# Masking attention weights on TensorE: a bf16 mask added to turned gaps, and the exponential at the PSUM eviction

**Profiler page.** The page is one execution under the profiler, slowest core; times in us unless marked ns, Lnnn a source line. Parts: engine busy times, 40 slices in busy tenths (PEclk is TensorE's granted clock), DMA queues, the critical chain, the costliest instruction groups (busy, mean ns, idle before and its releaser), DMA issues. The chain is left out here.

```text
span 5994.1 us, 82729 instructions
## 1 busy us (share of the span) xinstructions
PE 3890.3 (65%) x20996; PEld 1970.1 (33%) x20996; DVE 3918.8 (65%) x16193; ACT 3127.3 (52%) x5068; POOL 1664.4 (28%) x999
## 2 busy tenths in 40 slices
PE   6498885765276527655365676567526655665999
PEld 5344442333033313332133233233313332332444
DVE  2233225887788778877788788788868886884000
ACT  1011113785378537856386687478627865873000
POOL 0000002442144224423243344244314433441000
PEclk8799885565556655665566566556655665666999
DMA  2301010000000000000000000000000000002111
GB/s 90 134 29 43 36 43 23 4 4 17 2 5 4 17 2 4 4 17 4 2 4 14 8 4 4 17 5 4 13 6 5 4 13 8 4 4 86 71 71 59
DMA packets 84896, 133.13 MB, mean 22 GB/s; under 512 B 24749, under 2 KB 63297, under 8 KB 79714
## 3 DMA queue, kind: packets, MB, share of 16 engines
q1 hardware_dynamic: 53478, 80.75, 3.9%
q10 hardware_dynamic: 30876, 46.65, 2.1%
HBM read 82.53 MB, written 44.83 MB: 21 GB/s over the span
## 5 line engine op out<-in xcount | busy, mean ns | idle before, releaser
L855 POOL TENSOR_TENSOR near<-side,gap 128x512 f32<-128x512 fp8e4 (+14 forms) x480 | 1070.3, 2248 | 2186.8 <-DVE prob L1203 1930.8
L1000 ACT ACTIVATE junk<-gap,thr 128x512 fp8e4<-128x512 f32 (+14 forms) x960 | 1202.6, 1253 | 301.1 <-DVE thr L1102 258.7
L885 PE MATMUL at_ps_s<-at_kt,at_qt 32*128 32x512 f32 (+3 forms) x2560 | 998.1, 915 | 425.4 <-DVE gap L1065 383.5
L917 PE MATMUL at_ps_o<-pt,v_sb 128*32 128x128 f32 x8704 | 601.5, 360 | 727.0 <-ACT pt L984 720.8
L1117 DVE MAX8 cand<-near 128x8 f32<-128x128 f32 (+20 forms) x5280 | 931.8, 252 | 89.1 <-POOL near L855 82.5
L905 PE MATMUL at_ps_t<-at_id_sb,prob 128*128 128x128 f32 x4352 | 960.7, 373 | 0.0
L1065 DVE TENSOR_SCALAR_CACHE_REDUCE gap<-at_ps_s 128x1024 f32<-128x1024 f32 (+7 forms) x768 | 670.5, 910 | 310.1 <-PE at_ps_s L892 202.5
L1000 ACT ACTIVATE side<-gap,thr 128x512 fp8e4<-128x512 f32 (+14 forms) x480 | 600.4, 1251 | 456.5 <-DVE thr L1107 444.1
L841 POOL TENSOR_SCALAR gap<-gap,row_max 128x1792 f32<-128x1792 f32 (+15 forms) x512 | 594.1, 1177 | 673.1 <-DVE row_max L1072 371.1
L905 PEld LDWEIGHTS at_ps_t<-at_id_sb,prob 128*128 128x128 f32 x4352 | 682.6, 191 | 262.4 <-issue 231.8
L984 ACT ACTIVATE pt<-at_ps_t 128x512 f32<-128x512 f32 x1088 | 623.9, 589 | 245.9 <-PE at_ps_t L905 245.1
(11 more groups left out here) (164 smaller groups left out, 3770.0 us busy)
## 6 DMA issues: line engine op xcount, KB each, us to landing
qk_d<-qk SPq DMA_DIRECT2D x16, 1024.0 KB, 3.9
xin<-x SPq DMA_DIRECT2D x16, 512.0 KB, 3.9
xt_d<-xt ACTq DMA_DIRECT2D x16, 512.0 KB, 2.6
h_xt<-xt_d ACTq DMA_DIRECT2D x4, 2048.0 KB, 14.0
w_sb<-wqk SPq DMA_DIRECT2D x8, 1024.0 KB, 6.7
at_kt<-qk_d SPq DMA_DIRECT2D x8, 1024.0 KB, 5.2
at_qt<-qk_d SPq DMA_DIRECT2D x128, 64.0 KB, 1.9
at_d<-ot ACTq DMA_DIRECT2D x128, 64.0 KB, 1.6
```

Of the source, the lines that this page charges most:

```text
L855: nc.gpsimd.tensor_tensor(near[:, r % 2, 0:n], side[:, r, 0:n], gap_of(s, r, n), ALU.mult).then_inc(near_ready, 1)
L885: mm = pe.matmul(ps_s[:, ch % 2, k:k + w], qt[rows, s % 4], kt[rows, k0 + k:k0 + k + w], start=True, stop=not diagonal, skip_group_check=True)
L917: mm = pe.matmul(ps_o[HD * r:HD * (r + 1), 0:P], v_sb[:, j], pt[:, b % 2, bass.ts(r, P)], start=(j == 0), stop=(j == plan.tile[s]), skip_g ...
L1000: nc.scalar.activation(signs, gap_of(s, r, N), ACT.Sign, bias=thr[:, s % 3, r:r + 1], scale=-ODD, accum_out=sums[:, s % 2, n, r:r + 1], sa ...
```

**Timings so far.**

| | before |
|---|---|
| median of 3 runs | 5,998.3 us (5,995.2 to 6,009.12) |
| the profiled execution's own time | 5,996.2 us |
| its span | 5,994.1 us |
| PE (TensorE matmul) busy | 3,890.3 us, 65% |
| DVE (VectorE) busy | 3,918.8 us, 65% |
| ACT (ScalarE) busy | 3,127.3 us, 52% |
| POOL (GpSimd) busy | 1,664.4 us, 28% |
| mean granted TensorE clock | 0.663 |

**Task.**

```python
draft = jnp.einsum('bhqd,bhkd->bhqk', qr, kr)
draft = draft + jnp.where(causal_future, neg, 0.0)
num_remain = max(min(Sq, MIN_REMAIN), Sq - int(Sq * MASK_OUT))   # 205
_, draft_indices = jax.lax.top_k(draft, num_remain)
mask = full(neg); mask[draft_indices] = 0.0
mask = jnp.where(causal_future[None, None, :, :], neg, mask)
scores = jnp.einsum('bhqd,bhkd->bhqk', qr, kr) / np.sqrt(HD) + mask
attn = jax.nn.softmax(scores, axis=-1)
out = jnp.einsum('bhqk,bhkd->bhqd', attn, v)
```

**Modification.** ScalarE no longer writes exponentials ahead of the turn. Once the limit is settled, VectorE negates it, and ScalarE writes the positive part of (gap - limit) as bf16. TensorE turns the fp32 gaps themselves and adds to the same PSUM columns the mask times an identity scaled by 1e25. ScalarE's eviction of each block is now exp(-x). The sums are no longer made by VectorE: TensorE multiplies each evicted block by ones into the columns beside the products, and VectorE takes their reciprocal at the end of a slot, in place of a small reciprocal that TensorE turned and spread over the heads. GpSimd makes the first threshold. The gaps get four buffers in place of three, the masks two; all queries of a head group are loaded at once. Declarations of tiles and semaphores, and the query loads, are left out below.

```diff
-BIG = 1e20
+BIG = 1e10
+MASKED = -1e12
+LIFT = 1e25
 LEAST = 1e-20
-MASKED = -1e30
...
-        self.gap0 = [R * P * n for n in before([widest(i, 3) for i in range(3)])]
-        self.prob0 = [R * P * n for n in before([widest(i, 2) for i in range(2)])]
-def attention_program(nc, qk_d, vt_d, stat_d, at_d, ident, ident_bf, causal_bf, bits, ranks, floors, head_rows_d):
+        self.gap0 = [R * P * n for n in before([widest(i, 4) for i in range(4)])]
+        self.mask0 = [R * P * n for n in before([widest(i, 2) for i in range(2)])]
...
-        probs = sb("prob", [P, plan.prob0[2]])
+        gaps = sb("gap", [P, plan.gap0[4]])
+        masks = sb("mask", [P, plan.mask0[2]], BF16)
...
         @block.gpsimd
         def _(pool):
...
                     n = plan.keys[s]
                     pool.wait_ge(max_ready, PRIMED + NB * g + s + 1)
                     pool.sem_inc(pool_turns)
+                    if plan.search[s]:
+                        if plan.search0[s] == 0:
+                            pool.wait_ge(guess_in, PRIMED + 16 * g + 16)
+                            pool.sem_inc(pool_turns)
+                        nc.gpsimd.tensor_tensor(thr[:, s % 3], row_max[:, s % 2], guess[:, 0, plan.tile[s]], ALU.subtract).then_inc(thr_ready[0], 1)
                     for r in range(R):
                         nc.gpsimd.tensor_scalar(gap_of(s, r, n), gap_of(s, r, n), -1.0,
...
-                    if r == 0:
-                        pool.wait_ge(kept_ready, PRIMED + R * m)
-                        pool.sem_inc(pool_turns)
                     pool.wait_ge(near_read, PRIMED + R * m + (r - 1 if r >= 2 else 0))
                     pool.sem_inc(pool_turns)
                     nc.gpsimd.tensor_tensor(near[:, r % 2, 0:n], side[:, r, 0:n], gap_of(s, r, n), ALU.mult).then_inc(near_ready, 1)
...
                     if plan.search[s]:
                         if j == 0:
-                            pe.wait_ge(kept_ready, PRIMED + R * SE * g + R * plan.search0[s] + R)
+                            pe.wait_ge(mask_ready, PRIMED + R * SE * g + R * plan.search0[s] + R)
                     elif j == 0:
-                        pe.wait_ge(exp_ready, PRIMED + R * NB * g + R * s + R)
+                        pe.wait_ge(gap_ready, PRIMED + R * NB * g + R * s + R)
                     pe.wait_ge(pt_ready, PRIMED + BL * g + (b - 1 if b >= 2 else 0))
                     for r in range(R):
-                        mm = pe.transpose(ps_t[:, b % 2, bass.ts(r, P)], prob_of(s, r, plan.keys[s])[:, bass.ts(j, P)], id_sb[:])
+                        mm = pe.matmul(ps_t[:, b % 2, bass.ts(r, P)], gap_of(s, r, plan.keys[s])[:, bass.ts(j, P)], id_sb[:],
+                                       start=(r == 0), stop=not plan.search[s], is_transpose=True, skip_group_check=True)
+                    if plan.search[s]:
+                        for r in range(R):
+                            mm = pe.matmul(ps_t[:, b % 2, bass.ts(r, P)], mask_of(s, r, plan.keys[s])[:, bass.ts(j, P)], big_id[:],
+                                           start=False, stop=True, skip_group_check=True)
                     mm.then_inc(pt_turned, 1)
                 def times_v(s, j):
...
                         pe.wait_ge(out_ready, PRIMED + NB * g + s)
                     for r in range(R):
-                        mm = pe.matmul(ps_o[HD * r:HD * (r + 1), 0:P], v_sb[:, j], pt[:, b % 2, bass.ts(r, P)],
-                                       start=(j == 0), stop=(j == plan.tile[s]), skip_group_check=True)
+                        pe.matmul(ps_o[HD * r:HD * (r + 1), 0:P], v_sb[:, j], pt[:, b % 2, bass.ts(r, P)],
+                                  start=(j == 0), stop=(j == plan.tile[s]), skip_group_check=True)
+                    for r in range(R):
+                        mm = pe.matmul(ps_o[HD * r:HD * (r + 1), P:2 * P], ones[:], pt[:, b % 2, bass.ts(r, P)],
+                                       start=False, stop=(j == plan.tile[s]), skip_group_check=True)
                     mm.then_inc(pv_done, 1)
                 def blocks(
...
-                def turn_inverse(s):
-                    pe.wait_ge(inverse_ready, PRIMED + NB * g + s + 1)
-                    pe.wait_ge(share_ready, PRIMED + NB * g + s)
-                    if s and plan.search[s]:
-                        pe.wait_ge(flag_read, PRIMED + SE * g + plan.search0[s] + 1)
-                    pe.transpose(ps_x[0:R, P:2 * P], rden[:], id_sb[:]).then_inc(inverse_turned, 1)
-                def spread_inverse(s):
-                    pe.wait_ge(dent_ready, PRIMED + NB * g + s + 1)
-                    pe.matmul(ps_x[:, 2 * P:3 * P], head_rows[:], dent[:], start=True, stop=True).then_inc(inverse_spread, 1)
                 def raise_flag(s):
...
-                def copy_block(s, j):
+                def exp_block(s, j):
                     b = plan.block0[s] + j
                     act.wait_ge(pt_turned, PRIMED + BL * g + b + 1)
                     act.wait_ge(pv_done, PRIMED + BL * g + (b - 1 if b >= 2 else 0))
-                    nc.scalar.activation(pt[:, b % 2], ps_t[:, b % 2], ACT.Copy).then_inc(pt_ready, 1)
+                    nc.scalar.activation(pt[:, b % 2], ps_t[:, b % 2], ACT.Exp, scale=-1.0).then_inc(pt_ready, 1)
                 def probe(s, n, r):
                     m = SE * g + plan.search0[s]
...
                     nc.scalar.activation(signs, gap_of(s, r, N), ACT.Sign, bias=thr[:, s % 3, r:r + 1], scale=-ODD,
                                          accum_out=sums[:, s % 2, n, r:r + 1], saturate=False).then_inc(probed, 1)
-                def weights(s, r):
-                    N = plan.keys[s]
-                    if not plan.search[s]:
-                        act.wait_ge(gap_ready, PRIMED + R * NB * g + R * s + r + 1)
-                    sums_too = {} if plan.search[s] else {"accum_out": den[:, s % 2, r:r + 1]}
-                    nc.scalar.activation(prob_of(s, r, N), gap_of(s, r, N), ACT.Exp, scale=-1.0, **sums_too).then_inc(exp_ready, 1)
-                def copy_inverse(s):
-                    act.wait_ge(inverse_turned, PRIMED + NB * g + s + 1)
-                    nc.scalar.activation(dent[:], ps_x[0:R, P:2 * P], ACT.Copy).then_inc(dent_ready, 1)
-                def copy_share(s):
-                    act.wait_ge(inverse_spread, PRIMED + NB * g + s + 1)
-                    act.wait_ge(out_ready, PRIMED + NB * g + s)
-                    nc.scalar.activation(share[:], ps_x[:, 2 * P:3 * P], ACT.Copy).then_inc(share_ready, 1)
+                def make_mask(s, r):
+                    n = plan.keys[s]
+                    if r == 0:
+                        act.wait_ge(cut_ready, PRIMED + SE * g + plan.search0[s] + 1)
+                    nc.scalar.activation(mask_of(s, r, n), gap_of(s, r, n), ACT.Relu,
+                                         bias=cut[:, s % 2, r:r + 1]).then_inc(mask_ready, 1)
                 def store(s):
...
-                    if 0 <= k - 1 < NB:
-                        probes[0] += [lambda r=r: weights(k - 1, r) for r in range(R)]
-                    if 0 <= k - 2 < NB:
-                        copy_inverse(k - 2)
+                    if 0 <= k - 1 < NB and plan.search[k - 1]:
+                        masks_too = [lambda r=r: make_mask(k - 1, r) for r in range(R)]
+                        if here:
+                            p, w = probes[2], masks_too
+                            probes[2] = [p[0], p[1], w[0], p[2], w[1], p[3], w[2], w[3]]
+                        else:
+                            probes[2] = masks_too
...
+            V.tensor_scalar(big_id[:], idb_sb, LIFT, None, ALU.mult).then_inc(big_id_ready, 1)
...
+                    if ch == plan.chunk0[s]:
+                        dve.wait_ge(max_ready, PRIMED + NB * g + s)
+                    if s < 4:
+                        dve.wait_ge(pt_turned, PRIMED + BL * g)
+                    else:
+                        dve.wait_ge(pt_turned, PRIMED + BL * g + plan.block0[s - 3])
...
-                def first_guess(s):
-                    dve.wait_ge(max_ready, PRIMED + NB * g + s + 1)
-                    if plan.search[s]:
-                        V.tensor_tensor(thr[:, s % 3], row_max[:, s % 2], guess[:, 0, plan.tile[s]], ALU.subtract).then_inc(thr_ready[0], 1)
...
+                    if plan.search0[s] >= 2:
+                        dve.wait_ge(mask_ready, PRIMED + R * m - R)
+                    else:
+                        dve.wait_ge(mask_ready, PRIMED + R * SE * g)
+                    V.tensor_scalar(cut[:, s % 2], found_cut[:], -1.0, None, ALU.mult).then_inc(cut_ready, 1)
...
-                def keep(s, r):
-                    N = plan.keys[s]
-                    dve.wait_ge(exp_ready, PRIMED + R * NB * g + R * s + r + 1)
-                    V.scalar_tensor_tensor(prob_of(s, r, N), gap_of(s, r, N), cut[:, s % 2, r:r + 1],
-                                           prob_of(s, r, N), ALU.is_le, ALU.mult,
```

(78 more changed lines are left out.)

14 lines of the change are left out of this document (1 added, 13 removed).

**Effect.** Change in run time: +5.9%.

| | before | after |
|---|---|---|
| median | 5,996.75 us (5,995.14 to 6,009.12) | 6,351.98 us (6,348.19 to 6,364.35) |
| span of the profiled execution | 5,994.1 us | 6,347.5 us |
| TensorE busy | 3,890.3 us | 4,198.5 us |
| VectorE busy | 3,918.8 us | 3,338.2 us |
| ScalarE busy | 3,127.3 us | 3,113.0 us |

The change makes the kernel slower: a ratio of 1.0591, 95% interval 1.057 to 1.0612, 355 us. VectorE has 580 us less to do and ScalarE as much as before, yet the span is 353 us longer. TensorE has 308 us more, less than the time that was lost, and it is still idle for a third of the span. Whether its work or waiting made the new time is a question for the waits and for the experiments.

A forecast was written before the change was run, and what follows sets the result against it. The prediction took VectorE to lead attention, with TensorE beginning to bind after the change. VectorE's net 700 us less, with 200 given back to TensorE, made 5,998 - 500, or 5,500 us, range 5,290 to 5,780.

The forecast's parts named there:

- From VectorE a net 700 us, all on its path: VectorE in attention: dropping the 652.5 us multiply and part of the 114.2 idle before it saves a net 700 us.
- ScalarE stays about level: ScalarE in attention: loses 526.0 us of exponentials and two small copies per slot, gains a bf16 positive part of equal width.
- The exponential in the eviction costs nothing more: ScalarE's eviction of each block: evaluates the exponential within an eviction that already costs 589 ns.
- TensorE pays 950 us and begins to bind: TensorE in attention: sums add 601.5 us, masks 350, reaching 3,600 us; binding gives back 200 of the 700.
- A way to a slower kernel: Chain from turning to eviction to product: TensorE's extra 950 us lands there, VectorE's saving drowns, about 6,200 us; slower 0.08.

**Why the prediction was wrong.**

- **The main cause: the masks come late, and all engines wait behind them.** They sit on a path where nothing hides them. ScalarE writes them between its counts, after the limit and before the turn; the turn waits for the last, the next scores stand behind the turn, and VectorE's next threshold, on which ScalarE's next counts depend, stands behind the reading of those scores. In one large step TensorE stood 8.36 us for the mask, VectorE 8.42 us for scores and ScalarE 7.11 us for the threshold. With masks of 128 keys ScalarE had 410 us less to do and the kernel took 5,976 us, 376 less; with two pairs of score matmuls moved ahead of the first turn, and nothing else changed, it took 6,051.7 us in place of 6,352.0. The kernel before took 5,996.8.
- **"From VectorE a net 700 us, all on its path": the step that carried the sum, and it failed.** VectorE's busy time fell by 581 us, and the sum counted the whole term as time of the kernel. That was read off shares of the whole stage, where VectorE leads with 3,567.92 of 4,490 us. In a large step ScalarE was busy 37.55 of 42.60 us and VectorE 36.54, and the multiplies ran beside ScalarE's counts. Cutting them short in the kernel before, alone, took 512 us from VectorE and 222 us (3.8%) from the time; VectorE's wait for the last product of a slot rose from 48.4 to 317.1 us. So the path held less than half of the term before any cost of the change is counted. The Trainium skill, in "Perfetto Trace Analysis", section "Identifying the Most-Contended Engine", says to take the engine with the highest occupancy and optimize it first; this run agrees that there was something to gain there, and 43% is how much of it counted.
- **"ScalarE stays about level", and so costs nothing: right in busy time, wrong in place, and the step that turned a gain into a loss.** It was 3,127.3 us before and 3,113.0 after. But the exponentials needed no limit, and in a large step their 7.29 us filled a wait of ScalarE's for the next threshold; the masks need the limit and the turn needs them. As much work was moved from slack into the ring, and the prediction summed its length without asking what it then waits for and holds up. With the masks cut to 128 keys the whole loss of 355 us was gone.
- **The exponential in the eviction costs nothing more: right.** 589 ns before, 590 after. "ScalarE: Activation LUTs" of the Trainium skill, section "Table sets: the hidden batching unit", says that a cheap function such as relu lies in every table set; the trace agrees, with 8 table loads before ScalarE's counts in the kernel before and 8 after, one for each head.
- **"TensorE pays 950 us and begins to bind": wrong in size and in kind.** The groups came to 522.9 us (mask, estimated at 350) and 515.2 us (ones, estimated at 601.5). The 350 had no full working: the row that it names, 23.2 us for 122 bf16 matmuls, makes 820 us for four in each of 1,080 blocks, and the discount for back-to-back issue came from no row. The groups overlap in the timeline, so that their busy times don't add up: TensorE's busy time rose by 308 us, and the granted clock from 0.663 to 0.714. With 880 us of those groups taken out and every wait kept, the kernel still took 6,260 us, 92 less, at a granted clock of 0.673; the prediction had put 200 us on this term. TensorE delays the kernel mostly by where it waits.
- **A way to a slower kernel was named, at 6,200 us and with a chance of 0.08 for slower, but with the wrong link.** It had TensorE's added work in the chain from turn to eviction to product. The product's wait for the eviction in fact fell, from 720.8 to 454.1 us; the wait that arose is one step ahead, of the turn for the mask.
- **What stays open.** With the best order tried the change is still 1.0% slower than the kernel before, though the kernel before with its multiplies cut short shows that 222 us were to be had. Candidates are VectorE's wait for free gap buffers (312.8 us with two pairs moved ahead), its wait for ScalarE's counts, among which the masks stand (374.5 us there, 113.8 in the kernel before), and its reciprocal over 128x128 (122.5 us, with 177.4 us of waiting for the sums ahead of it). No run took them apart.

**What to carry to other kernels.**

Before work is taken off an engine, take windows of one step of the loop, at its largest size, and not of the stage: the engine with the highest average was there level with another. Where work is moved to another engine, look at what it waits for and what waits for it; equal busy time in a place with slack and in a place between a late result and its reader are different prices. On an engine that runs its list in order, a wait put in front of one instruction delays all behind it: put what others need soonest ahead of it. And a wait that holds one engine back may keep two engines from slowing each other: look at what an instruction takes beside the other engine's work before such a wait is dropped.

**What the runs showed of the hardware.**

- TensorE's granted clock over attention rose from 0.60 to 0.66 with the denser stream of matmuls (2,656.62 us busy in 4,490, then 2,970.50 in 4,850), and with the added matmuls taken out the mean of the whole run went from 0.714 to 0.673. The mean of a turn's matmul went with it: 349 ns, then 365.
- With the masks on VectorE (fp32 in, bf16 out), a mask of 1,792 keys took it 1,153 ns on average in the eight cases in which GpSimd was idle throughout, and 4,749 ns in the eight in which GpSimd worked throughout at its picks; the mean over all was 2,946 ns. The picks slowed too: from 3.84 us for one of 2,048 keys to 9.04 us for two, and from 1,075.3 to 1,169.3 us in all. ScalarE needed 1,780 ns for the mask of 1,792 keys, beside GpSimd's picks too. The Trainium skill's "ScalarE: Activation LUTs", section "Rules for kernel authors", gives relu to VectorE, by a figure for bf16; with these fp32 gaps the trace agrees while GpSimd is idle, and it is the other way round beside the picks.
- VectorE's reciprocal took 957 ns over 128x128 from PSUM, against 292 ns for the multiply of the same shape next to it.
